# The low part of h over all 128 rows of the stacked second weight chunk, in the routed experts' down product

## The chip, the core and the metric

The kernel runs on one core of a Trainium2 chip. The metric is the time of one execution on the device in microseconds (us). A core has TensorE (matmuls), VectorE, ScalarE, GpSimd and SyncE, each with a queue of its own, and 16 DMA engines. The profile calls them PE (with PEld for TensorE's loads of the stationary operand), DVE, ACT, POOL and SP.

## What is computed

Two feed-forward blocks with attention and a mixture of experts, and a linear-attention block between them. The change lies in the experts of both blocks. T is 2048 tokens, D = 256, 16 experts, 6 for each token, inner width I = 176:

```python
topv, topi = jax.lax.top_k(probs, K)
topv = topv / jnp.sum(topv, axis=-1, keepdims=True)
cw = jnp.zeros((T, E), t.dtype).at[jnp.arange(T)[:, None], topi].add(topv)
g = jnp.einsum('td,eid->eti', t, eg_w)
u = jnp.einsum('td,eid->eti', t, eu_w)
hh = jax.nn.silu(g) * u
routed = jnp.einsum('eti,edi,te->td', hh, ed_w, cw)
```

## The kernel before

All of it runs in one program. The expert layer is `moe_phase`, called once for each block (tiles named f1m_ and f2m_). Tokens are sorted into slots by expert; 128 slots of one expert are a tile, and there are 126 tiles in a layer (63 for the first half of the tokens, 63 for the second). fp32 products are made of parts: a value is cut in a high part in fp32r and the low rest, and `product` (L80 to L82) adds high x high, high x low and low x high.

For tile i the work goes round the engines. GpSimd gathers the 128 rows of z with an indirect DMA (L1353, `gather`), up to 8 tiles ahead (ZG = 8 buffers). TensorE turns z (`turn_z`, L1480, two 128 x 128 transposes); ScalarE writes the high part (`z_high`, L1583), VectorE the low part (`z_low`, L1831). TensorE multiplies it with gate and up weights (`up`, six matmuls of 352 columns, L80 to L82 twice). ScalarE makes silu (L1589), VectorE h = u * silu (`gate_up`, L1846 and L1847). TensorE turns h (`turn_h`, L1504); ScalarE and VectorE write the parts (L1595 and L1862). TensorE makes the down product (`down`, 256 columns); ScalarE scales it with the token's weight (`scale_out`, L1602) and issues the store to `yrows` (L1608, four buffers).

TensorE's order is written out: in round i it does `turn_z(i + 1)`, `up(i)`, `turn_h(i - 1)`, `down(i - 2)`. ScalarE's in round i: store of i-3, `z_high(i + 1)`, silu of i, high part of h of i-1, scaling of i-2. From round 74 on (BACK_FROM) GpSimd issues after each gather also a bring-back (`bring_back`, L1362): an indirect DMA that takes 128 rows of results of the first half back to their tokens, which VectorE adds to x (`add_back`, L1855, from round 72). The bring-backs of the second half, 48 of them, follow after the loop.

The inner width 176 needs two chunks on the 128 rows of TensorE: 128 and 48. The second chunk is stacked. Its weights are laid on rows 0 to 47 and again on rows 64 to 111, where rows 0 to 63 hold the high part and rows 64 to 127 the low part (`split_experts`); h holds its 48 values twice as well, with zeros in between:

```python
pool.tensor_copy(cut[:, 2 * DN2:EXPERT_ALL], raw[:, DN2:EXPERT_RAW]).then_inc(hi_cut, 1)
pool.tensor_tensor(cut[64:P, 2 * DN2:EXPERT_ALL], raw[64:P, DN2:EXPERT_RAW],
                   cut[64:P, 2 * DN2:EXPERT_ALL].bitcast(F32), ALU.subtract).then_inc(lo_cut, 1)
```

So one matmul of the high part of h over all 128 rows (L1515) gives high x high and high x low, and one of the low part over rows 0 to 63 (L1514) gives low x high.

Of the kernel before, what the change touches and what calls it, by code (L numbers as in the profile page):

```python
# [24 lines left out]
P = 128  # L25
# [15 lines left out]
EXPERT_HI = 2 * KT * INNER + D  # L41
EXPERT_RAW = EXPERT_HI + D
EXPERT_ALL = 2 * EXPERT_HI + D
# [34 lines left out]
def product(pe, out, a_hi, a_lo, b_hi, b_lo, first, last, shared_bank=False):  # L78

    pe.matmul(out, a_hi, b_hi, start=first, stop=False, skip_group_check=shared_bank)  # L80
    pe.matmul(out, a_hi, b_lo, start=False, stop=False, skip_group_check=shared_bank)  # L81
    return pe.matmul(out, a_lo, b_hi, start=False, stop=last, skip_group_check=shared_bank)  # L82
# [1090 lines left out]
def moe_phase(nc, tag, y, x, consts, drams, out_dram):  # L1173
# [4 lines left out]
    with ExitStack() as ctx:  # L1178
        new_sem = ctx.enter_context(phase_semaphores(nc))

        def sb(name, shape, dt=F32):
            return ctx.enter_context(nc.sbuf_tensor(f"{tag}_{name}", shape, dt))
# [30 lines left out]
        hT_hi, hT_lo = (sb(f"hT_{s}", [P, 2, 2 * P], F32R) for s in ("hi", "lo"))  # L1213
# [3 lines left out]
        ws = sb("ws", [P, EXPERTS, EXPERT_ALL], F32R)  # L1217
# [181 lines left out]
        def _(pe):  # L1399
# [107 lines left out]
            def down(i, e):  # L1507
                pe.wait_ge(h_split, i + 1)
                if i >= 2:
                    pe.wait_ge(scaled, i - 1)  # L1510
                out = bank[:, R_Y[i % 2], 0:D]
                product(pe, out, hT_hi[:, i % 2, 0:P], hT_lo[:, i % 2, 0:P], ws[:, e, 2 * KT * INNER:EXPERT_HI],
                        ws[:, e, EXPERT_HI + 2 * KT * INNER:2 * EXPERT_HI], True, False)
                pe.matmul(out, hT_lo[0:64, i % 2, P:2 * P], ws[0:64, e, 2 * EXPERT_HI:EXPERT_ALL], start=False, stop=False)  # L1514
                pe.matmul(out, hT_hi[:, i % 2, P:2 * P], ws[:, e, 2 * EXPERT_HI:EXPERT_ALL], start=False,  # L1515
                          stop=True).then_inc(down_done, 1)

# [37 lines left out]
            for i in range(SLOT_TILES + 2):  # L1555
                if i + 1 < SLOT_TILES:
                    turn_z(i + 1)
                if i < SLOT_TILES:
                    where[i] = up(i)
                if 0 <= i - 1 < SLOT_TILES:  # L1560
                    turn_h(i - 1)
                if i >= 2:
                    down(i - 2, where.pop(i - 2))
# [509 lines left out]
```

## Time and profile before

| | us |
|---|---|
| median of 3 runs | 3342.7 |
| lowest and highest | 3340.86, 3343.28 |
| the profiled execution, its own time | 3339.5 |
| its span from the first to the last instruction | 3337.9 |
| TensorE busy in the span | 2970.9 (89%) |
| VectorE, ScalarE, GpSimd busy | 2029.3, 1793.1, 1548.1 |
| mean granted clock of TensorE | 0.958 |

The tile loop of the first block lies from about 858 to 1171 us of the span, that of the second from about 2955 to 3269. TensorE's busy time counts a matmul from its start to a modelled end, and neighbouring matmuls overlap; how dense they are is read from start to start. A load (PEld) that starts ahead of its matmul lies under the matmul before.

### The profile page before, as it was taken

What the parts mean: (1) busy time and instruction counts of PE and PEld (TensorE: products, weight loads), DVE (VectorE), ACT (ScalarE), POOL (GpSimd) and SP (SyncE); (2) the same over time, 40 slices, a digit from 0 to 9 for tenths busy, and PEclk for the clock granted to TensorE, in tenths of its full rate; (3) what the DMA queues carried; (4) which work ended last, traced back from release to release, by engine and by line L of the source; (5) the groups of instructions that cost most, each with busy time, mean ns of one, the idle gap of its engine ahead of it and who ended that gap; (6) DMA issues with size and microseconds to landing.
All of it is one profiled execution on the core that took longest, in us unless ns stands there. A gap on an engine that the chain in (4) does not pass through costs nothing. (4 is left out here: it accounts for less than half of the span.)

```text
span 3337.9 us, 60933 instructions
## 1 busy us (share of the span) xinstructions
PE 2970.9 (89%) x18248; PEld 2577.3 (77%) x18248; DVE 2029.3 (61%) x5416; ACT 1793.1 (54%) x4653; POOL 1548.1 (46%) x1910
## 2 busy tenths in 40 slices
PE   6999999997799908999999998699999999779991
PEld 4888888886688806888878887588888888668881
DVE  6555555548455637777777777555555555745563
ACT  4555555545455506666666675455555555445550
POOL 2535353443336666565665665123232332233675
PEclk9999999999999958999999999799999999989995
DMA  2202021112635530000000000000000000263453
GB/s 73 86 14 90 21 76 34 63 56 85 265 114 148 144 100 20 1 20 8 17 11 4 17 1 1 26 14 14 14 14 14 14 1 1 85 249 115 145 169 101
DMA packets 121610, 204.09 MB, mean 61 GB/s; under 512 B 22338, under 2 KB 94660, under 8 KB 114884
## 3 DMA queue, kind: packets, MB, share of 16 engines
q0 software_dynamic: 26752, 91.55, 9.1%
q1 hardware_dynamic: 58096, 75.23, 6.6%
q10 hardware_dynamic: 36436, 33.19, 3.0%
q8 instruction: 177, 2.90, 0.4%
q14 instruction: 149, 1.22, 0.1%
HBM read 140.13 MB, written 59.78 MB: 60 GB/s over the span
## 5 line engine op out<-in xcount | busy, mean ns | idle before, releaser
L556 POOL TENSOR_TENSOR f2at_e<-f2at_e,f2at_rden 128x512 f32<-128x512 f32 (+3 forms) x256 | 176.3, 720 | 478.0 <-DVE f2at_rden L998 478.0
L556 POOL TENSOR_TENSOR f1at_e<-f1at_e,f1at_rden 128x512 f32<-128x512 f32 (+3 forms) x256 | 176.3, 718 | 367.0 <-DVE f1at_rden L998 367.0
L556 POOL TENSOR_TENSOR aa_e<-aa_e,aa_rden 128x512 f32<-128x512 f32 (+3 forms) x256 | 212.4, 857 | 173.6 <-DVE aa_rden L1005 173.6
L829 ACT ACTIVATE f2at_e<-f2at_s_ps,f2at_nmax 128x512 f32<-128x512 f32 (+3 forms) x256 | 132.9, 525 | 126.9 <-DVE f2at_nmax L972 126.8
L829 ACT ACTIVATE f1at_e<-f1at_s_ps,f1at_nmax 128x512 f32<-128x512 f32 (+3 forms) x256 | 132.9, 525 | 126.3 <-DVE f1at_nmax L972 126.3
L989 DVE CUSTOM_DVE_ANT_0 aa_e<-aa_s_ps,block_mask 128x512 f32<-128x512 f32 (+3 forms) x256 | 115.6, 489 | 123.8 <-PE aa_s_ps L82 123.8
L1353 POOL DMA_INDIRECT f2m_zg<-zrows,f2m_rows x126 | 121.1, 961 | 131.0 <-PE f2m_bank L1480 76.0
L1353 POOL DMA_INDIRECT f1m_zg<-zrows,f1m_rows x126 | 120.6, 957 | 128.9 <-PE f1m_bank L1480 79.5
L972 DVE TENSOR_REDUCE f2at_nmax<-f2at_s_ps 128x1 f32<-128x512 f32 (+3 forms) x256 | 113.3, 484 | 100.6 <-PE f2at_s_ps L682 100.5
L972 DVE TENSOR_REDUCE f1at_nmax<-f1at_s_ps 128x1 f32<-128x512 f32 (+3 forms) x256 | 113.3, 484 | 99.9 <-PE f1at_s_ps L682 99.8
L1015 DVE TENSOR_TENSOR f1at_pt_lo<-f1at_t_ps,f1at_pt_hi 128x384 fp32r<-128x384 f32 (+1 forms) x192 | 103.7, 596 | 95.1 <-ACT f1at_pt_hi L847 95.1
L1015 DVE TENSOR_TENSOR f2at_pt_lo<-f2at_t_ps,f2at_pt_hi 128x384 fp32r<-128x384 f32 (+1 forms) x192 | 103.7, 596 | 94.9 <-ACT f2at_pt_hi L847 94.9
L1831 DVE TENSOR_TENSOR f2m_zT_lo<-f2m_bank,f2m_zT_hi 128x256 fp32r<-128x256 f32 x126 | 53.5, 424 | 144.8 <-ACT f2m_zT_hi L1583 144.8
L1831 DVE TENSOR_TENSOR f1m_zT_lo<-f1m_bank,f1m_zT_hi 128x256 fp32r<-128x256 f32 x126 | 53.5, 425 | 144.2 <-ACT f1m_zT_hi L1583 144.2
L1855 DVE TENSOR_TENSOR x<-x,f_y 128x256 f32<-128x256 f32 x192 | 81.6, 425 | 92.6 <-DMA f_y<-yrows,f2m_from_slot 46.4
L854 ACT ACTIVATE f2at_ao_hi<-f2at_pv_ps 128x512 fp32r<-128x512 f32 x64 | 38.3, 598 | 169.1 <-PE f2at_proj_ps L82 106.6
L854 ACT ACTIVATE f1at_ao_hi<-f1at_pv_ps 128x512 fp32r<-128x512 f32 x64 | 38.3, 598 | 169.0 <-PE f1at_proj_ps L82 106.6
L566 POOL TENSOR_TENSOR aa_loc<-aa_loc,aa_rden 128x512 f32<-128x512 f32 x64 | 66.6, 1041 | 125.9 <-DVE aa_rden L1009 125.9
L839 ACT ACTIVATE aa_loc<-aa_s_ps,aa_nmax 128x128 f32<-128x128 f32 x256 | 90.8, 367 | 53.1 <-DVE aa_nmax L980 53.1
L1362 POOL DMA_INDIRECT f_y<-yrows,f2m_from_slot x96 | 92.2, 961 | 50.6 <-issue 24.1
L1362 POOL DMA_INDIRECT f_y<-yrows,f1m_from_slot x96 | 91.7, 956 | 51.3 <-issue 24.7
L80 PE MATMUL f1at_proj_ps<-f_hT_hi,f1at_wqk_hi 128*128 128x512 f32 x256 | 111.8, 437 | 0.0
(489 smaller groups left out, 12110.8 us busy)
## 6 DMA issues: line engine op xcount, KB each, us to landing
wsplit<-f1at_split_cut POOLq DMA_DIRECT2D x16, 1088.0 KB, 5.3
f1m_ws<-wsplit SPq DMA_DIRECT2D x16, 1088.0 KB, 10.1
f2m_ws<-wsplit SPq DMA_DIRECT2D x16, 1088.0 KB, 10.1
yrows<-f1m_yo ACTq DMA_DIRECT2D x126, 128.0 KB
yrows<-f2m_yo ACTq DMA_DIRECT2D x126, 128.0 KB
f1at_split_raw<-wraw_in POOLq DMA_DIRECT2D x18, 608.0 KB, 6.3
wshared<-f1at_split_cut POOLq DMA_DIRECT2D x2, 1088.0 KB, 5.0
f1m_sh<-wshared SPq DMA_DIRECT2D x1, 2176.0 KB, 7.8
```

Source lines behind the costliest of these rows:

```text
L80: pe.matmul(out, a_hi, b_hi, start=first, stop=False, skip_group_check=shared_bank)
L556: last = pool.tensor_tensor(w, w, rden[:, n % 2, int(linear), i:i + 1].to_broadcast([P, WIDTH[i]]), ALU.mult)
L829: last = act.activation(e[:, buf, E_AT[i]:E_AT[i] + WIDTH[i]], s_ps[:, (SU * n + unit) % S_BANKS, start:start + WIDTH[i]], ACT.Exp, bias=n ...
L839: last = act.activation(loc[:, buf, i, :], s_ps[:, LOCAL_BANK, P * i:P * i + P], ACT.Exp, bias=nmax[:, buf, i:i + 1], accum_out=den[:, buf ...
L854: act.activation(ao_hi[:, n % GROUP, :], pv_ps[:, 0, :], ACT.Copy).then_inc(ao_hi_done, 1)
L972: last = dve.tensor_reduce(nmax[:, n % 2, i:i + 1], s_ps[:, (SU * n + unit) % S_BANKS, start:start + WIDTH[i]], AX.X, ALU.max, negate=True)
L989: last = dve.tensor_tensor_reduce(e[:, n % 2, E_AT[i]:E_AT[i] + WIDTH[i]], s_ps[:, LINEAR_BANK[unit], start:start + WIDTH[i]], block_mask[ ...
L1015: dve.tensor_tensor(pt_lo[:, at], t_ps[:, unit, 0:w], pt_hi[:, at].bitcast(F32), ALU.subtract).then_inc(t_split, 1)
L1353: pool.indirect_dma_start(out=zg[:, i % ZG, :], out_offset=None, in_=zrows[:, :], in_offset=bass.IndirectOffsetOnAxis(ap=rows[:, i:i + 1], ...
L1362: pool.indirect_dma_start(out=y[:, c % BACK, :], out_offset=None, in_=yrows[t // HALF][:, :], in_offset=bass.IndirectOffsetOnAxis(ap=from_ ...
L1831: dve.tensor_tensor(zT_lo[:, i % 2, :], bank[:, R_X[i % 2], 0:KT * P], zT_hi[:, i % 2, :].bitcast(F32), ALU.subtract).then_inc(x_split, 1)
L1855: dve.tensor_tensor(x[:, t, :], x[:, t, :], y[:, c % BACK, :], ALU.add).then_inc(x_summed, 1)
```

## The change

In `down`, the matmul of h's low part in the second chunk reads all 128 rows of both operands, where it read rows 0 to 63. It thereby also adds low x low, from rows 64 to 111. The number of instructions and their order on every engine are the same as before, and so is what every other instruction reads and writes.

```diff
--- before.py
+++ after.py
@@ -1511,7 +1511,7 @@
                 out = bank[:, R_Y[i % 2], 0:D]
                 product(pe, out, hT_hi[:, i % 2, 0:P], hT_lo[:, i % 2, 0:P], ws[:, e, 2 * KT * INNER:EXPERT_HI],
                         ws[:, e, EXPERT_HI + 2 * KT * INNER:2 * EXPERT_HI], True, False)
-                pe.matmul(out, hT_lo[0:64, i % 2, P:2 * P], ws[0:64, e, 2 * EXPERT_HI:EXPERT_ALL], start=False, stop=False)
+                pe.matmul(out, hT_lo[:, i % 2, P:2 * P], ws[:, e, 2 * EXPERT_HI:EXPERT_ALL], start=False, stop=False)
                 pe.matmul(out, hT_hi[:, i % 2, P:2 * P], ws[:, e, 2 * EXPERT_HI:EXPERT_ALL], start=False,
                           stop=True).then_inc(down_done, 1)
```

## Rows read from the trace of the kernel before

**Rows 1.** The chain that ended last, 3003 to 3121 us, its shares by line.

```profile
by line: PE f2m_bank L80 18.7%; PE f2m_bank L82 18.5%; PE f2m_bank L81 18.5%; PE f2m_bank L1515 13.2%; PE f2m_bank L1514 12.9%; PE f2m_bank L1504 9.2%; PE f2m_bank L1480 9.1%
```

**Rows 2.** Stretch, length; busy us of PE, PEld, DVE, ACT, POOL; clock; DMA share; GB/s.

```profile
1000.00:1100.00 100.00, 100.00 (x630) 88.30 (x628) 58.97 (x276) 56.55 (x168) 66.60 (x70) 1.00 0.53 151
...
3000.00:3100.00 100.00, 99.83 (x627) 88.14 (x627) 50.98 (x253) 56.42 (x168) 39.97 (x42) 1.00 0.38 116
```

**Rows 3.** Timeline of TensorE: start, length, line. First transposes of tiles 17, 67, 125.

```profile
3002.43 0.38 PE L1480 MATMUL f2m_bank<-ident,f2m_zg 128*128 128x128 f32 x2
...
3122.01 0.27 PE L1480 MATMUL f2m_bank<-ident,f2m_zg 128*128 128x128 f32 x1
...
3260.72 0.27 PE L1480 MATMUL f2m_bank<-ident,f2m_zg 128*128 128x128 f32 x1
```

**Rows 4.** Timeline of TensorE, one tile of the second layer.

```profile
3099.74 0.28 PE L82 MATMUL f2m_bank<-f2m_ws,f2m_hT_lo 128*128 x1
3099.94 0.38 PE L1514 MATMUL f2m_bank<-f2m_ws,f2m_hT_lo 64*128 x1
3100.25 0.39 PE L1515 MATMUL f2m_bank<-f2m_ws,f2m_hT_hi 128*128 x1
3100.48 0.38 PE L1480 MATMUL f2m_bank<-ident,f2m_zg 128*128 128x128 f32 x2
3100.62 0.41 PE L80 MATMUL f2m_bank<-f2m_ws,f2m_zT_hi 128*128 x1
...
3101.36 0.32 PE L81 MATMUL f2m_bank<-f2m_ws,f2m_zT_hi 128*128 x1
3101.52 0.32 PE L82 MATMUL f2m_bank<-f2m_ws,f2m_zT_lo 128*128 x1
3101.68 0.38 PE L1504 MATMUL f2m_bank<-ident,f2m_h 128*128 128x128 f32 x2
...
3102.01 0.28 PE L81 MATMUL f2m_bank<-f2m_ws,f2m_hT_hi 128*128 x1
3102.13 0.28 PE L82 MATMUL f2m_bank<-f2m_ws,f2m_hT_lo 128*128 x1
3102.34 0.38 PE L1514 MATMUL f2m_bank<-f2m_ws,f2m_hT_lo 64*128 x1
```

**Rows 5.** Timeline of TensorE's loads, same tile.

```profile
3100.25 0.19 PEld L1515 LDWEIGHTS f2m_bank<-f2m_ws,f2m_hT_hi 128*128 128x128 f32 x1
...
3102.02 0.19 PEld L82 LDWEIGHTS f2m_bank<-f2m_ws,f2m_hT_lo 128*128 128x128 f32 x1
```

**Rows 6.** The loads of line 1514: durations min/median/max in ns, first and last start.

```profile
L1514 PEld LDWEIGHTS f2m_bank<-f2m_ws,f2m_hT_lo x126: 182/183/183, 2963.6 to 3267.9; 64*128 64x128 f32 x126
```

**Rows 7.** Timeline of ScalarE and VectorE, same tile; in brackets the idle time before.

```profile
3100.68 0.47 ACT L1602 ACTIVATE f2m_yo<-f2m_bank,f2m_cw_tile 128x256 f32<-128x256 f32 x1 [0.59 <-PE f2m_bank L1515]
...
3102.03 0.42 DVE L1831 TENSOR_TENSOR f2m_zT_lo<-f2m_bank,f2m_zT_hi 128x256 fp32r<-128x256 f32 x1 [1.18 <-ACT f2m_zT_hi L1583]
```

**Rows 8.** A stretch while the experts' weights stream in, as rows 2.

```profile
2985.00:2990.00 5.00, 3.71 (x21) 2.84 (x21) 2.00 (x10) 2.25 (x8) 1.47 (x2) 1.00 1.03 418
```

**Rows 9.** Waits of ScalarE, 2975 to 3003 us: total, times, longest.

```profile
ACT f2m_yo L1602 <- DMA yrows<-f2m_yo: 11.7, 7, 1.9
```

**Rows 10.** Timeline of GpSimd: gathers 74, 75, 125, bring-backs 0 and 48.

```profile
3123.13 0.96 POOL L1353 DMA_INDIRECT f2m_zg<-zrows,f2m_rows  x1 [1.44 <-PE f2m_bank L1480]
3124.39 0.96 POOL L1362 DMA_INDIRECT f_y<-yrows,f2m_from_slot  x1 [0.30 <-issue]
3125.65 0.96 POOL L1353 DMA_INDIRECT f2m_zg<-zrows,f2m_rows  x1 [0.30 <-issue]
...
3248.99 0.96 POOL L1353 DMA_INDIRECT f2m_zg<-zrows,f2m_rows  x1 [0.30 <-issue]
...
3271.62 0.95 POOL L1362 DMA_INDIRECT f_y<-yrows,f2m_from_slot  x1 [21.66 <-DMA yrows<-f2m_yo]
```

**Rows 11.** Timeline of VectorE: the first addition after the loop.

```profile
3274.36 0.42 DVE L1855 TENSOR_TENSOR x<-x,f_y 128x256 f32<-128x256 f32 x1 [7.11 <-DMA f_y<-yrows,f2m_from_slot]
```

## The prediction

> **What bounds the kernel now.** I read the chain that ended last first, over a stretch of the second expert layer's tile loop. It is made of TensorE lines alone [rows 1]: nobody's wait stands between two tiles, TensorE itself sets the pace. The stretches agree: TensorE is busy 99.8 to 100% of the time at granted clock 1.00 (the 2.4 GHz level) in both layers, VectorE and ScalarE 51 to 59% [rows 2]. The first product of one tile after another goes at (3122.01 - 3002.43) / 50 = 2.39 us per tile [rows 3]. There are 126 tiles in each of the two layers, so the two loops hold some 600 us of the 3337.9 us span.
>
> TensorE busy says little of how well it is used, since the matmuls overlap; so next I read start to start inside one tile [rows 4]. Two neighbouring matmuls of 256 columns on 128 rows start 0.12 us apart (L81 to L82, 3102.01 to 3102.13). Around the matmul on 64 rows, L1514, the steps are much longer for the same 256 columns: L82 to L1514 0.20 to 0.21 us, L1514 to L1515 0.31 us, L1515 to the next tile's transposes 0.23 us. That the last step isn't the price of going over to the transposes is seen earlier in the tile: L82 to L1504 is 0.16 us for 352 columns, the same as between two products of that width (3101.36 to 3101.52 to 3101.68). The loads tell where the time goes: the load of an ordinary product runs under the matmul before it (the load of L82 starts at 3102.02, its matmul at 3102.13), while the load of L1515 starts in the same hundredth as its matmul, 3100.25 [rows 4, 5]. So the array takes no new weights until the 64-row matmul is through, and waits likewise before it.
>
> The page TensorEngine Tiling (Array Packing) of the Trainium skill (section Key Properties) says that a change of tiling mode drains TensorE; a 64-row matmul between 128-row ones is two such changes. The trace agrees, with the 0.20 and 0.31 us steps beside 0.12.
>
> **The change, part by part.** No instruction is added, removed or moved. L1514 streams 256 columns as before; only its rows become 128.
>
> 1. Its own work. The load of 64 x 128 takes 183 ns [rows 6], the load of 128 x 128 takes 0.19 us [rows 5], so rows cost nothing in the load; the matmul's time goes by its 256 columns. Price 0.
> 2. The steps around it. Three steps of 0.205, 0.31 and 0.23 us should become 0.12 each: 0.085 + 0.19 + 0.11 = 0.39 us a tile (rounded up from 0.385 for the means over 21 tiles, which the two hundredths of a single row don't show better). Bounds: nothing, if the steps have another cause; 0.30, if the first step stays, because the sequencer computes an address ahead of L1514. I take 0.39, since all three steps then have one cause, the change of row count ahead of L1514 and behind it. New pace 2.39 - 0.39 = 2.00 us.
> 3. Does the rest keep up with 2.00? ScalarE: it waits 0.59 us in each tile before scaling the result [rows 7], 0.20 would be left. The tightest chain is the one for the next z: scaling of the tile before at 3100.68, then its store and the high part of z on ScalarE, then the low part on VectorE from 3102.03 to 3102.45 [rows 7], needed by the up product one tile after 3100.62, at 3103.01 [rows 4]. Slack 0.56 us, and 0.17 after the change. It fits, barely.
> 4. The start of each layer. While the experts' weights stream in (DMA engines busy throughout, 418 GB/s), TensorE is busy 3.71 of 5.00 us [rows 8]: ScalarE waits for its stores to leave (11.7 us over 7 tiles) [rows 9]. These weights land when they land. The ten or so tiles ahead of that would be 10 x 0.39 = 3.9 us earlier, but then meet the stall earlier. Between 0 and 3.9, I take 2 us.
> 5. From there to tile 67: 50 tiles at TensorE's pace [rows 3], 50 x 0.39 = 19.5 us.
> 6. From tile 67 on GpSimd is the question. After gather 74 it issues a gather and a bring-back for each tile, at 3123.13, 3124.39, 3125.65 us: 1.26 us each, 2.52 a tile, with nothing waited for but issue [rows 10]. That is already slower than TensorE's 2.39; only the lead of eight gathered buffers covers it. Its own series from gather 74 to gather 125 takes 3248.99 - 3123.13 = 125.86 us [rows 10]. Issue to use takes 3274.36 - 3271.62 = 2.74 us, from the first bring-back after the loop and the addition that waited for it [rows 10, 11]. Call the start of tile 67's transposes R (3122.01 now). Gather 74 starts at R + 1.12. With 2.00 us on TensorE, tile 74+c would be wanted at R + 14.0 + 2.00c, and its gather is there at R + 3.9 + 2.54c (2.54 is the mean over the series): they cross at c = 10.1 / 0.54 = about 19. So from tile 93 on TensorE waits for GpSimd. Gather 122 is issued 3 x 1.26 us before gather 125, at R + 1.12 + 122.1, lands at R + 125.9, and three tiles of 2.00 later tile 125 starts, at R + 131.9. Now it starts at 3260.72 - 3122.01 = R + 138.7 [rows 3]. Gain 6.8 us, instead of 58 x 0.39 = 22.6.
> 7. The last down products: three of them, 3 x 0.39 = 1.2 us less some latency at the very end; I take 0.8. The bring-backs of the second half then start as much earlier and take what they take.
>
> Sum for a layer: 2 + 19.5 + 6.8 + 0.8 = 29.1 us; for both 58.2. The profiled execution took 3339.5 us (1.6 around its span), the median of the runs is 3342.7, 3.2 more. 3339.5 - 58.2 = 3281.3, on the median's scale 3284.5; I say 3284.
>
> One rule of the skill speaks against the change. The Trainium skill's page TensorE: Matmul & The Clock Gate (section Part 3, What overlaps and what doesn't) says that a weight load overlaps a running matmul only when it goes to other rows. Were that all, 128-row neighbours would load in the open too, the 0.11 us of L1515's load would stay, and the gain per tile would be 0.28. The trace differs: the load of L82 on all 128 rows starts under the matmul of L81 [rows 5], so the forecast goes by the row.
>
> **The rivals.**
> - *A smaller gain in pace*: one of the three steps stays (0.28 to 0.30 saved), or the chain of item 3 with its 0.17 us of slack sets the pace at 2.1 to 2.2. With 0.30: 1.5 + 15 + 6.5 + 0.7 = 23.7 us a layer, 3295. With 0.20: 1 + 10 + 6.2 + 0.5 = 17.7, 3307. The second half hardly changes, since GpSimd's series ends it. For it: the slack is thin. Against: each step has a direct counterpart at 0.12.
> - *GpSimd doesn't take over*: it runs faster than its series when pressed. Then 59 tiles more gain 0.39, 23 in place of 7.6 us, and the time is 3342.7 - 89 = about 3254. Against: its 0.96 us of work and 0.30 of issue never vary while it waits for nobody [rows 10].
> - *The change does nothing*: the steps belong to the second chunk's operands, not to the 64 rows. 3342. Against: L1515 reads the same right operand as L1514, on 128 rows, and its long step is in front, where the row count changes.
> - *Slower*: from tile 93 on TensorE rests about 0.5 us in each tile; if its granted clock fell to the 1.2 GHz level for it, a tile would take up to 4.0 us in place of 2.39, 34 tiles lose 34 x 1.61 = 55 us against 31 gained before (2 + 19.5 + 25 x 0.39), for both layers 3342.7 + 47 = about 3390. It decides from some 19 such tiles a layer. Against: in the stall at the start TensorE rests 1.3 of 5 us, more than a quarter, and the clock is 1.00 there [rows 8].
>
> **How the numbers follow.** The forecast has 0.62, in 3276 to 3291 (the 0 to 3.9 of item 4 in two layers, and a landing of 2.7 to 3.2 us). The smaller pace has 0.23, 3292 to 3308. GpSimd not taking over 0.05; no effect 0.06; slower 0.03; 0.01 for the rest. The likeliest time is 3284; 3270 to 3305 leaves out the last four and a corner of the second. A change of 0.2%, 6.7 us, is about what a measurement of this kernel can tell from none. Faster by more has 0.62 + 0.23 + 0.05 and a little of the rest, 0.91; within it 0.06; slower 0.03.
>
> **What would show it.** In the new profile: L1514 a 128 x 128 form; the steps L82 to L1514 to L1515 to L1480 at 0.12 us, the load of L1515 starting ahead of its matmul; 2.00 us per tile between tiles 17 and 67 of both layers; from about tile 93 TensorE idle before L1480, with the gather's DMA as releaser, or VectorE idle before its addition, with the bring-back's DMA as releaser; GpSimd's series of 125.9 us unchanged; TensorE's idle time up although the kernel is faster. It is wrong if the steps stay (no gain), if TensorE waits for VectorE's low part in the first half (smaller gain), or if there is no wait in the second half (larger).

## The result and the profile after

The changed kernel takes 3312.95 us (median of 4 runs, 3307.73 to 3314.77) against 3342.99 us for the kernel before in the same comparison: ratio 0.9908, 95% interval 0.9896 to 0.9921. It is 30 us faster, where 59 were forecast, and lies outside the range of 3270 to 3305. Page of the changed kernel: the span, and TensorE's busy time, its share, matmuls.

```profile
span 3312.9 us, 60871 instructions
...
PE 2917.5 (88%) x18186; PEld 2556.1 (77%) x18248; DVE 2044.5 (62%) x5416; ACT 1815.7 (55%) x4653; POOL 1550.9 (47%) x1910
```

The 62 matmuls fewer than before are records missing from this trace; the weight loads are 18248 in both. The span of the profiled execution is 25.0 us shorter than that of before. Some 5 us that don't come from the change stand against it (the loop of the first layer, ahead of which no instruction is changed, begins at 862.9 us, before at 857.7); the two loops are 30.4 us shorter.

One tile of the second layer, timeline of TensorE (start, length, line), to be laid beside [rows 4]:

```profile
3051.04 0.28 PE L81 MATMUL f2m_bank<-f2m_ws,f2m_hT_hi 128*128 x1
3051.16 0.28 PE L82 MATMUL f2m_bank<-f2m_ws,f2m_hT_lo 128*128 x1
3051.27 0.28 PE L1514 MATMUL f2m_bank<-f2m_ws,f2m_hT_lo 128*128 x1
3051.39 0.28 PE L1515 MATMUL f2m_bank<-f2m_ws,f2m_hT_hi 128*128 x1
3051.51 0.38 PE L1480 MATMUL f2m_bank<-ident,f2m_zg 128*128 128x128 f32 x2
3051.77 0.42 PE L80 MATMUL f2m_bank<-f2m_ws,f2m_zT_hi 128*128 x1
```

The loads of the same tile, beside [rows 5]:

```profile
3051.16 0.19 PEld L1514 LDWEIGHTS f2m_bank<-f2m_ws,f2m_hT_lo 128*128 128x128 f32 x1
3051.28 0.19 PEld L1515 LDWEIGHTS f2m_bank<-f2m_ws,f2m_hT_hi 128*128 128x128 f32 x1
3051.41 0.23 PEld L1480 LDWEIGHTS f2m_bank<-ident,f2m_zg 128*128 128x128 f32 x2
```

L82 to L1514, to L1515, to the next transposes: 0.11 to 0.12 us each where [rows 4] had 0.20, 0.31 and 0.23, and each load starts a matmul ahead. That is the forecast, to the hundredth. But the first product L80 starts 0.26 us after the transposes, where it was 0.14 [rows 4]. In other tiles it is up to 0.55. First transposes of tiles 17, 67 and 125, beside [rows 3]:

```profile
2992.15 0.27 PE L1480 MATMUL f2m_bank<-ident,f2m_zg 128*128 128x128 f32 x1
...
3102.09 0.27 PE L1480 MATMUL f2m_bank<-ident,f2m_zg 128*128 128x128 f32 x1
...
3236.32 0.27 PE L1480 MATMUL f2m_bank<-ident,f2m_zg 128*128 128x128 f32 x1
```

Tile 17 to 67 takes 109.94 us, 2.20 us a tile: 0.19 faster than [rows 3], not 0.39. Tile 67 to 125 takes 134.23 us, where R + 131.9 was forecast.

What fills the 0.2 us is not an engine's wait. In 3000 to 3100 us the waits of TensorE's matmul rows show a single one of 0.2 us. It is in the rows of TensorE's sequencer (PEldq), which don't count as busy. Before, 3010 to 3090 us: for each kind the shortest, median and longest duration in ns. L1484 is the load of the tile's expert number into a register, with its arithmetic and its bound check. L1488 is a wait instruction at the head of `up`; it carries two conditions, `gated` of two tiles ago and `x_split` of this tile, which VectorE raises when it has written z's low part:

```profile
L1484 PEldq TENSOR_LOAD <-f2m_expert x34: 297/300/313, 3010.5 to 3089.5; - x34
L1484 PEldq FUSED_REGOPS  x34: 151/151/151, 3010.9 to 3089.9; - x34
L1484 PEldq SEQ_ASSERT  x33: 18/18/18, 3011.1 to 3087.8; - x33
...
L1488 PEldq EVENT_SEMAPHORE  x33: 130/401/563, 3011.2 to 3087.9; - x33
```

The same of the changed kernel, load and wait:

```profile
L1484 PEldq TENSOR_LOAD <-f2m_expert x37: 296/428/551, 3009.6 to 3088.3; - x37
...
L1488 PEldq EVENT_SEMAPHORE  x37: 51/51/98, 3010.6 to 3089.0; - x37
```

Before, the sequencer stood at L1488 for 401 ns in the median tile, at least 130. What it stood for is z's low part: in all 33 tiles the wait ends 33 to 35 ns after the event of x_split. A wait whose conditions are fulfilled takes 51 ns, so the sequencer had 0.35 us to spare in the median tile. After, L1488 takes 51, and z's low part has been there for 352 ns in the median: nobody else is late, the sequencer itself is, and every instruction of it, waits that have nothing to wait for included, is on the path. Its series without that standing is 2.39 - (0.40 - 0.05) = 2.04 us, more than the 2.00 that the array needs; and the register load, 300 ns before, now takes 428 in the median. 2.04 + 0.13 = 2.17, near the measured 2.20.

### The profile page after: what moved, and what is told of

It is laid out like the page before. It is cut to its first block and busy times, and to the rows that moved or that the text cites. A ratio compares the mean times of both kernels' runs of the same rounds, so it can differ in the third digit from the quotient of the medians.

```text
span 3312.9 us, 60871 instructions
## 1 busy us (share of the span) xinstructions
PE 2917.5 (88%) x18186; PEld 2556.1 (77%) x18248; DVE 2044.5 (62%) x5416; ACT 1815.7 (55%) x4653; POOL 1550.9 (47%) x1910
## 5 line engine op out<-in xcount | busy, mean ns | idle before, releaser
L1831 DVE TENSOR_TENSOR f2m_zT_lo<-f2m_bank,f2m_zT_hi 128x256 fp32r<-128x256 f32 x126 | 53.5, 424 | 112.3 <-ACT f2m_zT_hi L1583 112.3
L1831 DVE TENSOR_TENSOR f1m_zT_lo<-f1m_bank,f1m_zT_hi 128x256 fp32r<-128x256 f32 x126 | 53.5, 424 | 111.1 <-ACT f1m_zT_hi L1583 110.7
L572 POOL TENSOR_TENSOR aa_e<-aa_e,aa_loc 128x128 f32<-128x128 f32 x256 | 109.8, 461 | 5.0
## 6 DMA issues: line engine op xcount, KB each, us to landing
f1m_ws<-wsplit SPq DMA_DIRECT2D x16, 1088.0 KB, 10.1
f2m_ws<-wsplit SPq DMA_DIRECT2D x16, 1088.0 KB, 10.1
```

Of the source, the lines that this page charges most:

```text
L572: last = pool.tensor_tensor(w, w, loc[:, n % 2, i, :], ALU.add)
L1831: dve.tensor_tensor(zT_lo[:, i % 2, :], bank[:, R_X[i % 2], 0:KT * P], zT_hi[:, i % 2, :].bitcast(F32), ALU.subtract).then_inc(x_split, 1)
```

## Experiments

Two theories of the 2.20 us. **S**: TensorE's sequencer sets it. **C**: the chain of item 3 of the prediction, scaling, store, high part, low part, up product. (The experiments show that each sets a pace of its own: S the 2.20, C the 2.065 that is left without S.) Two more were tested beside them: **D**, that changing between 64 and 128 rows is what costs, and **G**, that GpSimd's lead of eight tiles bounds the second half. Paces are those of the second layer, tile 17 to 67; the first layer differs by at most 0.01 us a tile.

**e1: three waits less, after the change.** TensorE waits in `turn_z(i)` for x_split, in `up(i)` for gated, and in `turn_h(i)` for h_split. Each value was already waited for by an earlier `up`, `turn_h` or `down` of the same queue, so dropping them changes no order. For the sequencer the three are two instructions, L1478 and L1502: `gated` shared L1488 with x_split, and that instruction stays. So the series gets some 0.25 us shorter, from 2.04 to 1.79, and not the 0.36 of the expectation; it is still under 2.00.

```diff
 def turn_z(i):
-    if i >= 2:
-        pe.wait_ge(x_split, i - 1)
 def up(i):
-    if i >= 2:
-        pe.wait_ge(gated, i - 1)
 def turn_h(i):
-    if i >= 2:
-        pe.wait_ge(h_split, i - 1)
```

> The changed kernel, without three waits of TensorE per tile that its own earlier waits already imply (x_split in turn_z, gated in up, h_split in turn_h). Theory S: after the change TensorE's sequencer sets the pace, 2.20 us a tile; each of its instructions takes its time whether or not anybody is late. Without the three wait instructions its series is 0.13 + 0.13 + 0.11 = 0.36 us shorter, 1.84 us, under the array's 2.00, so tiles 17 to 67 go at 2.00 to 2.05 us and the time is 3284 to 3295. Rival C: the chain scaling, store, high part, low part, up product sets the 2.20 us; waits that are fulfilled anyway cost nothing, pace 2.20 and 3313.

3298.09 us, ratio to before 0.9865 (0.985 to 0.9879). Tiles 17, 67, 125 (the lines have moved by two), the register load, 3010 to 3090 us, and one tile's low part on VectorE (L1831 elsewhere, L1825 here) with the product that needs it:

```profile
2980.58 0.27 PE L1478 MATMUL f2m_bank<-ident,f2m_zg 128*128 128x128 f32 x1
...
3083.84 0.27 PE L1478 MATMUL f2m_bank<-ident,f2m_zg 128*128 128x128 f32 x1
...
3218.69 0.27 PE L1478 MATMUL f2m_bank<-ident,f2m_zg 128*128 128x128 f32 x1
```

```profile
L1482 PEldq TENSOR_LOAD <-f2m_expert x39: 296/301/313, 3010.7 to 3089.1; - x39
```

```profile
3052.43 0.42 DVE L1825 TENSOR_TENSOR f2m_zT_lo<-f2m_bank,f2m_zT_hi 128x256 fp32r<-128x256 f32 x1 [0.79 <-ACT f2m_zT_hi L1577]
...
3053.13 0.41 PE L80 MATMUL f2m_bank<-f2m_ws,f2m_zT_hi 128*128 x1
```

103.26 / 50 = 2.065 us a tile. The 2.20 was the sequencer's, as S has it: nothing was taken from the chain, and C would have left the pace at 2.20.

But 2.065 is not the array's pace, 2.00, nor the sequencer's, 1.79. It is C's. From the start of the low part to the product are 0.70 us here, where [rows 7] and the 3103.01 of item 3 have 0.98: the product now waits for z. In each of the 39 tiles from 3010 to 3090 us the wait for x_split ends 79 to 80 ns after its event, and the product starts 0.26 us after the end of the low part in the median tile, never less; before it was 0.55, in the changed kernel 0.53. (This wait has one condition, and its record shows 51 ns although it waits: here the standing lies in the gap ahead of the record, 0.32 us in the median where it is 0.06 at L1488 before. So 51 ns means "fulfilled" only for the instruction with two conditions.)

The time misses the range of 3284 to 3295 by 3 us, for the second half, which stays at 134.85 us. The load is back at 301 ns.

**e2: the same three waits less, before the change.**

> The kernel before, without the same three waits. Theory S: the array needs 2.39 us a tile there with its 64-row matmul, the sequencer has some 0.3 us to spare in which it waits; pace 2.39, time 3343, the same as before within 0.2%. Rival: if the waits hold TensorE up in themselves, it gets faster here as well, by up to 0.36 x 252 = 90 us.

3344.18 us, ratio 0.9997 (0.9989 to 1.0006), pace 2.39. The waits are free as long as the array is the slower of the two. The same edit is worth some 15 us once the other change is in.

**e10: one wait less, after the change** (that of `turn_z` alone).

> The changed kernel without one of the three waits, that of turn_z on x_split. Theory S: the sequencer's series gets one instruction shorter, 0.13 us: pace 2.05 to 2.08 us in tiles 17 to 67 (2.20 less 0.13), time 3298 to 3307. If the longer register load (0.42 us on the mean in place of 0.30) is only a consequence of the sequencer having no lead, it goes back to 0.30 and the pace is bounded by the array and the load's variation, 2.06. Rival C: 2.20 and 3313.

3296.51 us, ratio 0.9858 (0.9835 to 0.9881). Tiles 17 and 67:

```profile
2980.66 0.27 PE L1478 MATMUL f2m_bank<-ident,f2m_zg 128*128 128x128 f32 x1
...
3083.82 0.27 PE L1478 MATMUL f2m_bank<-ident,f2m_zg 128*128 128x128 f32 x1
```

The wait with two conditions at the head of `up`, 3010 to 3090 us:

```profile
L1486 PEldq EVENT_SEMAPHORE  x38: 51/152/260, 3011.7 to 3088.0; - x38
```

103.16 / 50 = 2.06 us: one instruction of 0.13 us is as good as the two of e1 (the time is 1.5 us better than expected). What is left over the 2.00 isn't these waits: the sequencer stands again, 152 ns in the median, and in the median tile its wait ends 34 ns after the event of x_split. It has some 0.1 us to spare, and C sets the pace.

**e3 and e4: the expert of each tile fixed in the program**, after and before the change. This leaves out register load, address arithmetic and the wait on a register; the output is another.

```diff
-e1 = pe.value_load(expert1[0:1, i:i + 1], min_val=1, max_val=EXPERTS)
+e1 = min(EXPERTS, i % HALF_SLOTS // 4 + 1)
 pe.wait_ge(w_ready, e1)
...
-e = bass.ds(e1 - 1, 1)
+e = e1 - 1
```

> The changed kernel with the expert of each tile fixed in the program (four tiles each in order) in place of read from the computed list; the output is another. No register load, no address arithmetic, no wait on a register on TensorE. Theory S: the sequencer is far ahead of the array, pace 2.00 us in tiles 17 to 67, GpSimd's series of 126 us bounds the rest, 3282 to 3290. Rival C: pace stays at 2.20, 3313.

> The kernel before with the expert of each tile fixed in the same way; the output is another. Theory S and rival C: the array's 2.39 us with the 64-row matmul stand, 3343 within 0.2%. If the register load costs time on the path in the kernel before too, faster by up to 0.3 x 252 = 76 us.

After: 3294.62 us, ratio 0.9853 (0.9839 to 0.9867). Before: 3347.89 us, ratio 1.0002 (0.9991 to 1.0012). Tiles 17, 67, 125 of the changed kernel so, and its wait at L1488, 3010 to 3090 us:

```profile
2978.99 0.27 PE L1480 MATMUL f2m_bank<-ident,f2m_zg 128*128 128x128 f32 x1
...
3079.41 0.27 PE L1480 MATMUL f2m_bank<-ident,f2m_zg 128*128 128x128 f32 x1
...
3213.39 0.27 PE L1480 MATMUL f2m_bank<-ident,f2m_zg 128*128 128x128 f32 x1
```

```profile
L1488 PEldq EVENT_SEMAPHORE  x40: 1067/1163/1173, 3010.3 to 3088.3; - x40
```

100.42 / 50 = 2.008 us a tile: the array's own pace, 2.00 forecast. The sequencer now stands at L1488 for 1.16 us in each tile. TensorE's rows show no pause here, the first product starts 0.14 us after the transposes in every tile, as in [rows 4], so 2.008 is what the array needs. The chain of item 3 fits into it only here, where no address is computed between the wait and the product: the product starts 0.16 us after the end of z's low part, 0.26 in e1. The time misses the expected 3282 to 3290 by 5 us; the kernel before took 3346.4 in this comparison, 3 more than in the first, and the second half 133.98 us.

**e6 and e7: the register load twice**, before and after the change (`pe.value_load` repeated on a line of its own).

> The kernel before, with TensorE's register load of the expert's number done twice per tile. Theory S: the sequencer's series, 2.07 us with 0.32 us of slack, grows by 0.36 us with its gap to 2.43 us or more, just over the array's 2.39: pace 2.43 to 2.55, time 3350 to 3380. Rival C: register loads are off the path, 2.39 and 3343.

> The changed kernel, with the same second load. Theory S: the two kernels' sequencers do the same, so this one goes at the pace of e6, 2.43 to 2.6 us, and is within some 10 us of it, 3350 to 3380; the change brings nothing any more. Rival C: 2.20 and 3313.

Before: 3441.04 us, ratio 1.0289 (1.0272 to 1.0307). After: 3431.25 us, ratio 1.0258 (1.0238 to 1.0278). Tiles 17 and 67 of each:

```profile
3058.66 0.27 PE L1480 MATMUL f2m_bank<-ident,f2m_zg 128*128 128x128 f32 x1
...
3196.17 0.27 PE L1480 MATMUL f2m_bank<-ident,f2m_zg 128*128 128x128 f32 x1
```

```profile
3059.11 0.27 PE L1480 MATMUL f2m_bank<-ident,f2m_zg 128*128 128x128 f32 x1
...
3195.57 0.27 PE L1480 MATMUL f2m_bank<-ident,f2m_zg 128*128 128x128 f32 x1
```

2.75 and 2.73 us a tile. The two kernels, 0.39 us apart in what the array needs, go at nearly one pace, 10 us apart in the end: S again. The size was priced wrongly, 3350 to 3380: I had counted the load with its gap, 0.36 us, and not the arithmetic and the bound check that come with each, 0.65 in all. 2.07 + 0.65 = 2.72.

**e8: both matmuls of the second chunk on 64 rows**, in the kernel before; high x low of that chunk is left out.

```diff
-pe.matmul(out, hT_hi[:, i % 2, P:2 * P], ws[:, e, 2 * EXPERT_HI:EXPERT_ALL], start=False,
+pe.matmul(out, hT_hi[0:64, i % 2, P:2 * P], ws[0:64, e, 2 * EXPERT_HI:EXPERT_ALL], start=False,
```

> The kernel before, with the high part of h in the second chunk multiplied on rows 0 to 63 as well (L1515 as L1514); high x low of that chunk is left out of the output. Theory D: the cost is in changing between 64 and 128 rows, not in the 64 rows: going in 0.21, coming out some 0.2 with the exposed load behind it, and the step between the two 64-row matmuls has no drain; pace 2.39 us within 0.05, time 3343 within 10. Rival E: every 64-row matmul is itself slow by some 0.2 us; pace 2.5 to 2.6, time 3370 or more. If the rows have nothing to do with it, the steps stay as they are.

3333.16 us, ratio 0.9963 (0.9948 to 0.9979). Timeline of TensorE, its loads, and tiles 17 and 67:

```profile
3051.43 0.28 PE L82 MATMUL f2m_bank<-f2m_ws,f2m_hT_lo 128*128 x1
3051.64 0.38 PE L1514 MATMUL f2m_bank<-f2m_ws,f2m_hT_lo 64*128 x1
3051.86 0.28 PE L1515 MATMUL f2m_bank<-f2m_ws,f2m_hT_hi 64*128 x1
3052.07 0.44 PE L1480 MATMUL f2m_bank<-ident,f2m_zg 128*128 128x128 f32 x2
3052.26 0.41 PE L80 MATMUL f2m_bank<-f2m_ws,f2m_zT_hi 128*128 x1
```

```profile
3051.64 0.18 PEld L1514 LDWEIGHTS f2m_bank<-f2m_ws,f2m_hT_lo 64*128 64x128 f32 x1
3051.74 0.19 PEld L1515 LDWEIGHTS f2m_bank<-f2m_ws,f2m_hT_hi 64*128 64x128 f32 x1
3052.07 0.20 PEld L1480 LDWEIGHTS f2m_bank<-ident,f2m_zg 128*128 128x128 f32 x2
```

```profile
3005.37 0.33 PE L1480 MATMUL f2m_bank<-ident,f2m_zg 128*128 128x128 f32 x1
...
3122.12 0.33 PE L1480 MATMUL f2m_bank<-ident,f2m_zg 128*128 128x128 f32 x1
```

Between the two 64-row matmuls the second load starts under the first matmul (3051.74 in 3051.64), and the step is 0.22; I read it as the first one's exposed load, 0.10 (3051.64 to 3051.74), and its 256 columns, 0.12. Into the 64 rows it is 0.21, out of them 0.21, and the first transpose pays an exposed load: L1480 to L80 0.19 where 0.14 was [rows 4]. So the row count of a matmul costs nothing and each change of it costs a drain of 0.09 us and an exposed load of about 0.11 (0.06 ahead of a transpose): theory D. E would have made the kernel slower. The pace is 116.75 / 50 = 2.335 us, 0.005 outside the expected band, as the load exposed ahead of a transpose is the shorter one.

**e5 and e9: fifteen gather buffers**, after the change without the three waits, and before the change.

```diff
-ZG, AHEAD, YO, HOT, BACK = 8, 6, 4, 4, 8
-BACK_FROM, BACK_ADD = 74, 72
+ZG, AHEAD, YO, HOT, BACK = 15, 6, 4, 4, 8
+BACK_FROM, BACK_ADD = 81, 76
```

(The seven new buffers lie in the half of y that the bring-backs don't use; three bring-backs follow the last gather.)

> The changed kernel without the three waits (as e1), with 15 gather buffers in place of 8 (7 of them in the unused half of y), the bring-backs from round 81 in place of 74 and their additions from round 76 in place of 72; three bring-backs of the first half are left for after the last gather. Theory G, from the prediction: in the second half GpSimd's series of 2.52 us a tile outlasts its lead of eight tiles; with fifteen it lasts to the end, the stretch from tile 67 to tile 125 falls from 133 to 135 us to 120 to 123 us (58 x 2.065 = 120), and the time by some 24 us against e1, to 3270 to 3280. Rival: if TensorE's stretch after tile 67 is long for another reason (the DMA's load, VectorE's additions), it stays at 133 and the time at 3298.

> The kernel before with the 15 gather buffers and the rounds 81 and 76 of e5 and nothing else. Theory G: before the change the lead of eight tiles covers GpSimd's series, TensorE doesn't wait for a gather after tile 67, so more buffers bring nothing: tile 67 to 125 stays at 138.7 us and the time at 3343, within 0.2%. Rival: the second half was held by GpSimd in the kernel before as well, and it gets faster by 10 us or more.

After: 3280.81 us (3278.31 to 3283.39), ratio 0.9809 (0.9795 to 0.9824). Before: 3344.83 us, ratio 0.9991 (0.998 to 1.0002). Tiles 17, 67, 125 of the first, 67 and 125 of the second:

```profile
2974.17 0.27 PE L1489 MATMUL f2m_bank<-ident,f2m_zg 128*128 128x128 f32 x1
...
3077.92 0.27 PE L1489 MATMUL f2m_bank<-ident,f2m_zg 128*128 128x128 f32 x1
...
3202.62 0.27 PE L1489 MATMUL f2m_bank<-ident,f2m_zg 128*128 128x128 f32 x1
```

```profile
3128.51 0.27 PE L1491 MATMUL f2m_bank<-ident,f2m_zg 128*128 128x128 f32 x1
...
3266.84 0.27 PE L1491 MATMUL f2m_bank<-ident,f2m_zg 128*128 128x128 f32 x1
```

124.70 us after tile 67 in place of 134.85, and 138.33 in place of 138.71 where TensorE is slower than the gathers' lead needs. Theory G holds. 120 to 123 was expected: after tile 67 VectorE still waits 9.6 us for bring-backs, in 10 waits, and TensorE behind it 3.2 us for z's low part, in 4. The buffers and the rounds 81 and 76 were changed together, so what each gives isn't separated. The start of the layer costs 2 us more than with eight buffers (48.64 us to tile 17, 46.61 in e1), so the whole falls 1 us short of the expected 3270 to 3280. This is the fastest kernel of the study, 63 us under the kernel before in its comparison.

## Why the prediction was wrong

- **Item 2, the three steps: right.** 0.39 us a tile of the array, and the load of a 128-row matmul under its predecessor. The drain at a change of row count, as TensorEngine Tiling (Array Packing), section Key Properties, of the Trainium skill has it, is what e8 shows by itself. The rule of the Trainium skill's page TensorE: Matmul & The Clock Gate (section Part 3, What overlaps and what doesn't), that a load overlaps a matmul only on other rows, isn't borne out: all three loads shown above overlap on the same rows. The forecast was right to go by the row.
- **Item 3 is the step that failed**: "Does the rest keep up with 2.00?" asked ScalarE, VectorE and the chain between them, and not TensorE's own sequencer. The sequencer had 0.35 us to give in the median tile, 0.08 at least, and 0.39 were taken; with the longer register load it sets 2.20. It stood in the trace of before: the row of L1488, 401 ns, was to be read, and 2.39 - 0.35 = 2.04 > 2.00 to be written. The sequencer was seen only as a possible reason for the first step. And the answer for the chain, "It fits, barely", was wrong too: of the 0.56 us that were called slack, from the end of z's low part to the product, 0.26 (e1) or 0.22 (e10) are the way itself, through the sequencer's wait and address computation. 0.30 to 0.34 of slack are less than the 0.39 taken away. Without the sequencer's bound the pace is the 2.06 to 2.065 of e10 and e1, not 2.00, and the time some 3297.
- **Item 4**: 2 us a layer forecast, 0.2 and 1.4 measured (tile 0 to 17: 46.41 and 45.80 us, before 46.59 and 47.18). ScalarE waits for its stores as before, for longer; 2966 to 2993 us, total, times, longest:

```profile
ACT f2m_yo L1602 <- DMA yrows<-f2m_yo: 13.1, 8, 2.4
```

- **Item 5**: 19.5 us forecast, 10.1 and 9.6 measured. This is the term that was mis-sized by item 3; in e1 it is 16.4 and 16.3, with fixed experts 19.3 and 19.2.
- **Item 6**: 6.8 us forecast, 3.5 and 4.5 measured. GpSimd's series is as forecast. Gathers 74 and 125, beside [rows 10]:

```profile
3103.50 0.96 POOL L1353 DMA_INDIRECT f2m_zg<-zrows,f2m_rows  x1 [1.19 <-DVE f2m_cw_tile L1838]
...
3229.55 0.96 POOL L1353 DMA_INDIRECT f2m_zg<-zrows,f2m_rows  x1 [0.30 <-issue]
```

126.05 us for 125.86; gather 125 starts at R + 127.46, 127.0 forecast. And the waits are those announced, 3200 to 3230 us:

```profile
DVE x L1855 <- DMA f_y<-yrows,f2m_from_slot: 4.2, 6, 1.6
...
PE f2m_bank L1480 <- DMA f2m_zg<-zrows,f2m_rows: 0.7, 2, 0.4
```

What was too short is the time from issue to use, taken as 2.74 us from the quiet stretch after the loop [rows 10, 11]. Gather 122 of the second layer and the transposes of its tile are 3.46 us apart, and in the first layer one pair of transposes stands 1.83 us for its gather:

```profile
3225.76 0.96 POOL L1353 DMA_INDIRECT f2m_zg<-zrows,f2m_rows  x1 [0.30 <-issue]
...
3229.22 0.38 PE L1480 MATMUL f2m_bank<-ident,f2m_zg 128*128 128x128 f32 x2
```

```profile
1137.18 0.44 PE L1480 MATMUL f1m_bank<-ident,f1m_zg 128*128 128x128 f32 x2 [1.83 <-DMA f1m_zg<-zrows,f1m_rows]
```

From there to tile 125 the second layer takes 7.1 us, 2.37 a tile, where 6.0 were reckoned.
- **Item 7**: 0.8 us forecast, 0.6 measured.

Sum: 14.3 and 16.1 us for 29.1 forecast. Of the rivals, "a smaller gain in pace" is what came, with the wrong reason and a pace of 2.1 to 2.2 that was named; its 3307 took 17.7 us a layer, too much by item 6 above all. That rival named the chain of item 3, which is only the bound behind the sequencer. GpSimd did take over. The clock, by which the rival "slower" lives, stayed at 1.00 through the second layer's loop from 3000 to 3236 us. In the first layer it gave way once: in 1135 to 1140 us, around that wait of 1.83 us, TensorE is busy 2.74 of 5 us, and the granted clock is 0.84 there and 0.82 in 1140 to 1145 (between the levels 1.2 and 2.4 GHz), then 1.00 again. Before the change it is 1.00 in all of 1100 to 1162 us.

**Open.** Why the register load takes 0.43 us in place of 0.30 when the sequencer has no lead: it returns to 0.30 with three waits less, with one wait less and with two loads, which no theory here explains. That z's low part holds TensorE at 2.065 in e1 is read from its records, where the wait ends behind it in every tile; no run made the chain itself shorter.

## What to carry to other kernels

A matmul on fewer rows between full ones is paid twice, at each change of row count, and zero rows in the stack cost nothing: fill up to the neighbours' row count. Before counting on a faster engine, look at how long its sequencer stands at its waits per tile, in the records of the waits and in the gaps ahead of them; that is its slack, and it is the next bound if register loads, address arithmetic and waits already implied by earlier ones fill the rest. A wait that costs nothing before a change can cost 15 us after it, in a chain through several engines the time from the last producer's end to the consumer's start is not all slack (0.22 to 0.26 us of 0.56 here), and a producer that is covered by a lead of buffers has to be priced against the new pace.

## What the runs showed of the hardware

- A change between 64 and 128 rows costs 0.09 us of drain (0.21 us in place of 0.12 from start to start) and a weight load of about 0.11 us in the open, 0.06 ahead of a transpose (e8 and [rows 4]).
- A wait instruction of TensorE's sequencer takes 51 ns and 0.11 to 0.13 us with what surrounds it, also when it is fulfilled; a register load with arithmetic and bound check takes 0.65 us of its time.
- A wait instruction with two conditions shows its standing as its duration (401 ns before, 1163 in e3), one with a single condition as a gap ahead of a record of 51 ns (e1).
